# One step more of software pipelining on VectorE in a cross-attention and routed feed-forward kernel, with a new order inside each step

## The diff under test

The loop has one step more (`B + 5`). On VectorE the residual part of a tile (`mixed`) goes from the end of step `i` for `ends(i - 2)` to the beginning of step `i` for `ends(i - 3)`; logits, top values, picks and mask (`routed`) go from `ends(i - 3)` to `ends(i - 4)`, and slots and gates (`ranked`) to `ends(i - 5)`. The row maximum of the scores (`negmax`) goes ahead of the normalization of the context (`ctx_norm`), and the normalized residual (`h_sb`) to the end of the step. TensorE turns x and the context ahead of the probabilities, does the ranks of `ends(i - 5)` between the mix and q, turns `h_sb` two steps later, and its waits on `slot_sum` and `h_t_copied` are for tiles that ended two steps earlier. ScalarE copies x and the context ahead of the probabilities, and does the router's exponentials for `ends(i - 5)`, ahead of the copy of the mix; the copy of the mix stands, as before, ahead of the exponentials of the scores. GpSimd does the residual's statistics first in the step, and the sum of masks and the scatters one and two steps later. The arithmetic is unchanged. In the diff below, the removed lines of VectorE and some of its waits are left out.

```diff
@@ -288,7 +288,7 @@
         MADE = 24
         IDENT_MADE = 4
         LATE = 21
-        STEPS = range(-2, B + 4)
+        STEPS = range(-2, B + 5)
...
-                t = ends(i - 4)
+                t = ends(i - 5)
...
             def step(i):
+                t = ends(i - 3)
+                if t is not None:
+                    s = t % 2
+                    pool.wait_ge(resid_stats, t + 1)
+                    pool.tensor_tensor(rrs[s][:, 0:1], rmv[s][:, 1:2], eps_cols[:, 0:1], ALU.add).then_inc(resid_var, 1)
+                    pool.wait_ge(resid_var, t + 1)
+                    pool.tensor_tensor(rrs[s][:, 1:2], rrs[s][:, 0:1], mhalf[:, 0:1], ALU.pow).then_inc(resid_rstd, 1)
                 b = batch(i + 2)
...
-                t = ends(i - 3)
+                t = ends(i - 4)
...
-                t = ends(i - 2)
-                if t is not None:
-                    s = t % 2
-                    pool.wait_ge(resid_stats, t + 1)
...
-                t = ends(i - 3)
+                t = ends(i - 5)
                 if t is not None:
                     s4 = t % SLOTS
                     pool.wait_ge(slots_made, t + 1)
...
             def step(i):
-                b = batch(i - 2)
-                if b is not None:
-                    s = b % 2
-                    act.wait_ge(probs_transposed, b + 1)
...
                 t = starts(i)
...
-                if b is not None:
                     s = b % 2
-                    act.wait_ge(rowmax_made, b + 1)
+                    act.wait_ge(probs_transposed, b + 1)
...
+                        act.wait_ge(mix_made, b - 1)
+                    act.activation(probs_t[s][:, 0:2, :], probs_ps[:, 0:2 * LQ].rearrange("p (t q) -> p t q", q=LQ), ACT.Copy)
+                    act.activation(probs_t[s][0:KT[2], 2, :], probs_ps[0:KT[2], 2 * LQ:3 * LQ],
+                                   ACT.Copy).then_inc(probs_t_copied, 1)
+                t = ends(i - 5)
                 if t is not None:
                     s, s4 = t % 2, t % SLOTS
...
+                b = batch(i - 2)
+                if b is not None:
+                    act.wait_ge(mix_made, b + 1)
...
+                b = batch(i - 1)
+                if b is not None:
+                    s = b % 2
+                    act.wait_ge(rowmax_made, b + 1)
...
+                t = ends(i - 5)
+                if t is not None:
                     act.wait_ge(h_transposed, t + 1)
                     act.activation(tok[:, :, cut(t)], h_ps.rearrange("p (c q) -> p c q", c=2), ACT.Copy).then_inc(h_t_copied, 1)
+                t = ends(i - 4)
+                if t is not None:
+                    act.wait_ge(top_vals, t + 1)
...
             def step(i):
                 new, met, rated = batch(i + 2), batch(i + 1), batch(i - 1)
                 new_x, met_x = starts(i + 2), starts(i + 1)
-                mixed, routed, gated = ends(i - 2), ends(i - 3), ends(i - 4)
+                mixed, routed, ranked = ends(i - 3), ends(i - 4), ends(i - 5)
                 if new is not None:
...
                     for k in range(3):
                         ins = dve.bn_stats(c6[new % 2][:, k, :], c_sb[new % SLOTS][:, k, :])
                     ins.then_inc(ctx_stat6, 1)
...
+                if mixed is not None:
+                    m2, m4 = mixed % 2, mixed % SLOTS
+                    dve.wait_ge(attn_made, mixed + 1)
+                    dve.reciprocal(rinv[m2][:, :], attn_ps[:, D1:D1 + 1]).then_inc(rinv_made, 1)
...
+                    dve.tensor_scalar(x_part[m2][:, :], attn_ps[:, RB:RB + NE], x_dev[:, mixed % 8:mixed % 8 + 1], None,
+                                      ALU.mult).then_inc(x_part_made, 1)
                 if routed is not None:
                     r2, r4 = routed % 2, routed % SLOTS
                     dve.wait_ge(resid_rstd, routed + 1)
...
                         dve.wait_ge(meta_made, routed - 1)
                     dve.scalar_tensor_tensor(rec[r2][:, 0:NE], logit_part[r2][:, :], rrs[r2][:, 1:2], br_s[:, :], ALU.mult,
                                              ALU.add).then_inc(logit_sum, 1)
...
+                if mixed is not None:
...
+                    dve.scalar_tensor_tensor(resid[m4][:, :], attn_ps[:, 0:D1], rinv[m2][:, 0:1], x_sb[mixed % 8], ALU.mult,
+                                             ALU.add).then_inc(resid_made, 1)
...
+                    dve.scalar_tensor_tensor(logit_part[m2][:, :], attn_ps[:, RA:RA + NE], rinv[m2][:, 0:1], x_part[m2][:, :],
+                                             ALU.mult, ALU.add).then_inc(parts_read, 1)
                 if routed is not None:
...
                     dve.max(rec[r2][:, NE:NE + 8], rec[r2][:, 0:NE]).then_inc(top_vals, 1)
+                if mixed is not None:
...
+                    dve.bn_stats(r6[m2][:, :], resid[m4][:, :]).then_inc(resid_stat6, 1)
+                if rated is not None:
+                    s = rated % 2
+                    dve.wait_ge(scores_made, rated + 1)
+                    dve.tensor_reduce(negmax[s][:, :], bank[s][0:LQ, 0:LK], AX.X, ALU.max, negate=True).then_inc(rowmax_made, 1)
+                if mixed is not None:
...
+                    dve.bn_aggr(rmv[m2][:, :], r6[m2][:, :]).then_inc(resid_stats, 1)
                 if routed is not None:
...
+                    dve.max_index(idx8[r2][:, :], rec[r2][:, NE:NE + 8], rec[r2][:, 0:NE]).then_inc(top_idx, 1)
                 if met is not None:
                     s, s4 = met % 2, met % SLOTS
                     dve.wait_ge(ctx_rstd, met + 1)
...
                                                 rs[s][:, 1, k:k + 1], ALU.subtract, ALU.mult)
                     ins.then_inc(ctx_norm, 1)
                 if routed is not None:
...
+                    dve.tensor_copy(h_sb[r4][:, WHO:WHO + TOP], idx8[r2][:, 0:TOP]).then_inc(idx_float, 1)
+                if ranked is not None:
+                    k2, k4 = ranked % 2, ranked % SLOTS
+                    dve.wait_ge(rank_made, ranked + 1)
+                    dve.tensor_tensor(slotf[k2][:, :], rank_ps, iota_slot[:, :], ALU.add).then_inc(slot_sum, 1)
                 if met_x is not None:
                     s = met % 2
                     if met_x >= 2:
...
                     dve.tensor_scalar(z1[met_x % 2], x_sb[met_x % 8], mv[s][:, 3, 0:1], rs[s][:, 1, 3:4],
                                       ALU.subtract, ALU.mult).then_inc(x_norm, 1)
                 if routed is not None:
...
                     dve.tensor_tensor(picks[r2][:, :, :], iota_e[:, :].unsqueeze(1).to_broadcast([P, TOP, NE]),
                                       h_sb[r4][:, WHO:WHO + TOP].unsqueeze(2).to_broadcast([P, TOP, NE]),
                                       ALU.is_equal).then_inc(picks_made, 1)
+                if ranked is not None:
...
+                    dve.tensor_tensor(slotp[k2][:, :, :], picks[k2][:, :, :],
+                                      slotf[k2][:, :].unsqueeze(1).to_broadcast([P, TOP, NE]),
+                                      ALU.mult).then_inc(slot_picks, 1)
+                if new_x is not None:
...
+                    dve.bn_stats(x6[new_x % 2][:, :], x_sb[new_x % 8]).then_inc(x_stat6, 1)
+                if routed is not None:
...
+                        dve.tensor_reduce(mask[r2][:, :], picks[r2][:, :, :].rearrange("p k e -> p e k"), AX.X,
+                                          ALU.add).then_inc(mask_made, 1)
+                if ranked is not None:
...
+                        dve.tensor_reduce(slot[k4][:, :], slotp[k2][:, :, :], AX.X, ALU.add).then_inc(slots_made, 1)
                 if new is not None:
                     n2 = new % 2
...
                     for k in range(3):
                         ins = dve.bn_aggr(mv[n2][:, k, :], c6[n2][:, k, :])
                     ins.then_inc(ctx_stats, 1)
+                if ranked is not None:
+                    dve.wait_ge(meta_made, ranked + 1)
+                    dve.reciprocal(rsum[k2][:, :], h_sb[k4][:, SUM:SUM + 1]).then_inc(rsum_made, 1)
                 if routed is not None:
...
+                    dve.tensor_scalar(h_sb[r4][:, 0:D1], resid[r4][:, :], rmv[r2][:, 0:1], rrs[r2][:, 1:2], ALU.subtract,
+                                      ALU.mult).then_inc(h_made, 1)
+                if ranked is not None:
...
+                    dve.scalar_tensor_tensor(gates_all[:, ranked, 0:NE], exps[k2][:, :], rsum[k2][:, 0:1], mask[k2][:, :],
+                                             ALU.mult, ALU.mult).then_inc(gates_made, 1)
...
@@ -1063,22 +1064,22 @@
 
             pe.wait_ge(fold_q_ready, 1)
             def step(i):
+                if i > 0 and starts(i) is not None:
+                    turn_x(starts(i))
+                if i > 0 and batch(i) is not None:
+                    turn_ctx(i)
                 b = batch(i - 2)
                 if b is not None:
                     s = b % 2
                     pe.wait_ge(probs_made, b + 1)
                     if b >= 1:
```

(120 more changed lines are left out.)

57 lines of the change are left out of this document (2 added, 55 removed).

## The program it belongs to

```python
x = x + xattn(_layernorm(x), ctx_768)       # x (32, 100, 256), ctx (32, 361, 192)
x = x + ffn(_layernorm(x))

def xattn(modality1, modality2, ...):
    x1 = layernorm(modality1, ln1_g, ln1_b)
    x2 = layernorm(modality2, ln2_g, ln2_b)
    q = x1 @ Wq + bq
    k = x2 @ Wk + bk
    v = x2 @ Wv + bv
    scores = jnp.einsum('bqe,bke->bqk', q, k) * scaling
    attn = jax.nn.softmax(scores, axis=-1)
    ctx = jnp.einsum('bqk,bke->bqe', attn, v)
    return ctx @ Wo + bo

def ffn(x, ...):                             # E = 31 experts, K = 3 picks for each token
    shared = _gelu(x @ ws1 + bs1) @ ws2 + bs2
    aff = jax.nn.softmax(x @ Wr + br, axis=-1)
    vals, idx = jax.lax.top_k(aff, K)
    gates = jnp.sum(jax.nn.one_hot(idx, E, dtype=x.dtype) * vals[..., None], axis=-2)
    # for each expert: acc + g * (gelu(x @ W1 + B1) @ W2 + B2)
    return shared + routed + x
```

## Baseline

| | before |
|---|---|
| median of 3 runs | 520.27 us (519.37 to 523.24) |
| the profiled execution | 520.24 us, span 518.6 us |
| TensorE busy | 465.6 us (90%) |
| VectorE busy | 360.3 us (69%) |
| ScalarE busy | 248.9 us (48%) |
| GpSimd busy | 324.4 us (63%) |
| granted TensorE clock, mean of the span | 0.985 |
| HBM traffic | 97.55 MB, mean 188 GB/s |

### One profiled run, no edit

One profiled execution on the slowest core, in us unless ns is written; L12 is line 12 of the kernel. 1 busy time (PEld: TensorE's weight loads), 2 busy tenths in 40 slices (PEclk: granted clock), 3 DMA queues, 4 the chain that ended last, 5 costly groups with the idle time before them and its releaser, 6 DMA issues.

```text
span 518.6 us, 13609 instructions
## 1 busy us (share of the span) xinstructions
PE 465.6 (90%) x3168; PEld 403.3 (78%) x3168; DVE 360.3 (69%) x1614; ACT 248.9 (48%) x823; POOL 324.4 (63%) x382
## 2 busy tenths in 40 slices
PE   8798887898878898878799999999999999999992
PEld 8586666677656676657699888889999999989892
DVE  4949798787987779674557666666667666662684
ACT  1445554555564555646345444445554545553220
POOL 3325768475775758656058888888887887775000
PEclk9999999989998999999999999999999999999997
DMA  7655757666664993459359999998888998885999
GB/s 231 173 154 183 244 183 225 206 189 218 201 210 138 329 284 124 149 166 345 89 117 184 182 175 189 188 149 138 137 136 136 141 140 139 130 128 61 347 348 318
DMA packets 81152, 97.55 MB, mean 188 GB/s; under 512 B 9201, under 2 KB 65906, under 8 KB 81074
## 3 DMA queue, kind: packets, MB, share of 16 engines
q1 hardware_dynamic: 60786, 70.79, 45.3%
q0 software_dynamic: 19248, 25.40, 29.9%
q10 hardware_dynamic: 1040, 0.48, 0.4%
HBM read 54.91 MB, written 41.73 MB: 186 GB/s over the span
## 4 chain that ended last, share of the span: by engine, by line
PE 63%; DVE 15%; SPq 4%; POOL 4%; issue 4%; DMA 3%; ACT 1%; DVEq 0%; POOLq 0%; ACTq 0%
PE bank L1244 18%; PE bank L1255 17%; PE bank L1233 4%; DVE w_all L760 3%; PE bank L1101 2%; PE bank L1089 2%; PE bank L1090 2%; PE bank L1126 2%; PE bank L1104 2%; PE bank L1076 2%; PE bank L1125 2%; DMA w_all<-sum 2%; POOL rrs L544 2%; SPq L464 1%; POOL expert_rows_in L552 1%
## 5 line engine op out<-in xcount | busy, mean ns | idle before, releaser
L574 POOL DMA_INDIRECT sum<-y_sb,token x105 | 166.8, 1589 | 56.8 <-issue 26.0
L672 ACT ACTIVATE up<-bank,b_all 128x128 f32<-128x128 f32 x260 | 81.1, 363 | 103.3 <-PE bank L1244 49.0
L1244 PE MATMUL bank<-xtt,w1b 128*128 128x128 f32 x840 | 111.3, 275 | 0.3 <-ACT xtt L698 0.3
L1255 PE MATMUL bank<-w_all,up 128*128 x420 | 108.9, 382 | 0.3 <-issue 0.3
L1244 PEld LDWEIGHTS bank<-xtt,w1b 128*128 128x128 f32 x840 | 102.1, 192 | 0.9 <-ACT xtt L698 0.5
L967 DVE TENSOR_SCALAR y_sb<-bank,gate,inverse 128x256 f32<-128x256 f32 x105 | 57.1, 544 | 55.6 <-PE bank L1255 29.1
L552 POOL DMA_INDIRECT expert_rows_in<-xt,slot x75 | 79.1, 1054 | 23.3 <-issue 22.1
L1255 PEld LDWEIGHTS bank<-w_all,up 128*128 128x128 f32 x420 | 71.7, 191 | 6.2 <-issue 0.7
L959 DVE COPY w1b<-w_all 128x512 f32 x105 | 48.4, 461 | 17.9 <-issue 6.5
L698 ACT ACTIVATE xtt<-bank 128x256 f32<-128x256 f32 x105 | 40.1, 383 | 40.9 <-PE bank L1233 20.6
L1233 PE MATMUL bank<-ident,xt 128*128 128x128 f32 x210 | 40.3, 274 | 0.7 <-DMA xt<-expert_rows_in 0.5
(11 more groups left out here) (198 smaller groups left out, 936.9 us busy)
## 6 DMA issues: line engine op xcount, KB each, us to landing
xt<-expert_rows_in SPq DMA_DIRECT2D x105, 132.0 KB
w_all<-in_w SPq DMA_DIRECT2D x47, 256.0 KB, 3.8
w_all<-in_ctx SPq DMA_DIRECT2D x32, 288.0 KB
w_all<-sum SPq DMA_DIRECT2D x15, 384.0 KB, 7.2
sum<-pad_rows SPq DMA_DIRECT2D x1, 3328.0 KB
w_all<-in_x SPq DMA_DIRECT2D x25, 128.0 KB, 3.5
sum<-y_sb SPq DMA_DIRECT2D x25, 128.0 KB
sum<-xt SPq DMA_DIRECT2D x25, 128.0 KB
```

The costliest lines, as they stand in the source:

```text
L574: pool.indirect_dma_start(sums[s], bass.IndirectOffsetOnAxis(ap=token[sx][:, 0:1], axis=0), y_sb[sx][:, :], None, compute_op=ALU.add).then ...
L672: ins = act.activation(up[s][:, m * P:m * P + P], up_ps[s][:, m * P:m * P + P], ACT.Gelu, bias=b1_all[:, e, m:m + 1].rearrange("p o n -> p ...
L1244: mm = pe.matmul(up_ps[s][:, m * P:m * P + P], w[:, c * INTER + m * P:c * INTER + m * P + P], xtt[s][:, c * P:c * P + P], start=(c == 0), ...
L1255: mm = pe.matmul(down_ps[s], up[s][:, m * P:m * P + P], w, start=(m == 0), stop=(m == 1))
```

## Forecast, written ahead of the run

No engine was taken as full in the attention stage; a TensorE-VectorE loop inside each step bound it. The sum was 520.3 - 13 (shorter steps) + 3.5 (drain), about 511 us, between 503 and 521 us.

## On the chip

Change in run time: -1.2%.

The changed kernel takes 516.62 us, median of 10 runs (510.95 to 518.29), against 522.36 us for the kernel before in runs beside it. The medians are 5.7 us apart. The ratio, taken of the means, is 0.9875, 95% interval 0.9833 to 0.9917, which is 6.5 us of 522.36.

A forecast was written before the change was run, and what follows sets the result against it.

The forecast's parts named there:

- The mechanism: Attention stage: reading mask, rank and attention product a step later removes in-step waits; TensorE's two are 15.7 of 130 us.
- 31 times 0.42 is 13 us: Attention loop: about half the 25 us of TensorE waits comes back, each step falling from 6.67 to about 6.25 us.
- The drain: Loop's end, before the table: later masks and slots, and last sums behind GpSimd's scatters, cost an estimated 3 to 4 us.
- busy work stays the same: Attention steps: work stays at about 5.6 us a step on TensorE and 5.4 us on VectorE.
- The other side: Attention loop: GpSimd's statistics behind three scatters cost 6 us, plus 4 us drain: 530 us; slower by over 1%, chance 0.11.

## Review

### Why the prediction was right, and where a term was off

**The mechanism: right for TensorE's waits, and shown.** The prediction had a loop between VectorE and TensorE inside a step: mask, then rank, then slots, then TensorE's next step; with the pieces a step later, nobody would wait for them. From 23 to 232 us TensorE waited 13.1 us for the slots and 10.2 us for the mask in the kernel before. In the change both waits are gone, and TensorE's idle time up to the expert stage fell from 39.7 to 29.8 us. That is the main cause of the 1.25% that was gained. With the later steps kept and x, the context, their copies and the row maximum put back in their old places, both waits stayed gone and the kernel took 516.3 us, ratio 0.990 (0.987 to 0.994) to the kernel before.

Two readings of the code inside it were wrong. The prediction said that the rank is read a step later, but TensorE makes the rank of `ends(i - 5)` in the step in which VectorE reads it, and VectorE's wait for it did not fall (6.4 us before, 7.6 after). It also said that TensorE's wait is for the slots of older tiles. They are older, but VectorE makes them two steps later too, so they are still those of its last step. As the code stands, what can take this wait away is the place of the rank: its mask is a step old, so the rank is done between the mix and q and no longer at the end of TensorE's step, and VectorE adds up the slots in the middle of its own. No run moved the rank alone.

**What the prediction left out: the order.** It put the whole gain down to the later steps. The new order alone, with no step moved, took 511.9 us, ratio 0.983 (0.977 to 0.990). Turning x and the context ahead of the probabilities hides the wait on the slots: with the row maximum alone put first, that wait stayed at 13.0 us and the kernel at 519.7 against 520.0 us, and with the turns ahead as well it was gone. So the two halves are two cures for one wait. They are worth about 0.010 and 0.017 of the time alone and 0.0125 together, and the change is not faster than the new order alone. Only with x turned behind the probabilities did both together come out lower (0.974), with an interval that still overlaps. That the forecast held is in part luck, since the edit carried this second cure. The change does need the early row maximum: with it put back late the changed kernel took 522.9 us, because TensorE's step then waited 23.7 us for ScalarE, which waited for the row maximum, which stood behind VectorE's wait for the rank.

**The size of the gain in the loop: the term that was mis-sized.** "31 times 0.42 is 13 us" measured 6.6 us in the profiled executions: the steps run from 23.2 to 223.5 us instead of 230.1. The ratio's 6.5 us with 3.2 us of drain in them put it at an estimated 9.7 us; the profiled execution of the change was 2.0 us above its median and that of the kernel before 2.1 us below. What held it down is told best by TensorE's idle and busy time from 20 us to the first product of the expert stage, one profiled execution of each kernel:

| kernel | ratio to before | idle, us | busy, us | granted clock | last turn of the probabilities to expert stage, us |
|---|---|---|---|---|---|
| before | 1 | 39.7 | 198.8 | 0.98 | 28.4 |
| new order alone | 0.983 | 34.6 | 196.2 | 0.99 | 28.0 |
| later steps alone | 0.990 | 27.6 | 206.5 | 0.94 | 31.3 |
| the change | 0.9875 | 29.8 | 205.3 | 0.93 | 31.6 |
| the change, row maximum late | 1.003 | 36.4 | 208.4 | 0.93 | 31.4 |
| the change, copy of q ahead of the exponentials | 0.980 | 29.9 | 197.6 | 0.97 | 31.3 |
| the change, x turned behind the probabilities | 0.974 | 28.2 | 197.4 | 0.98 | 32.7 |

- Busy time. The prediction said that busy work stays the same. The matmuls do, but at a clock of 0.93 instead of 0.98 they took 6.5 us more, two thirds of the idle time that came back. This trace is the change's slowest execution. Over all its executions the mean clock was 0.970, and 0.978 over the 32 of the kernel before that stand beside the other runs; by the slope given below that is an estimated 2.3 us.
- A new wait. TensorE's step now begins with x's turn, which writes to the PSUM bank that also holds q, and so waits for ScalarE's copy of q, 14.7 us from 23 to 232 us. With x turned behind the probabilities the wait was 3.8 us and the kernel took 507.8 us, ratio 0.974 (0.966 to 0.981). The idle time there is only 1.6 us less, as 8.2 us of wait went to the mix. The Trainium skill, "PSUM — Partial Sum Buffer", section "PSUM bank collisions raise a hardware error", says that TensorE and ScalarE may not access one bank within the same partition at the same time. No run here shows it, since none took this wait out or put x and q in different banks.

**The drain: right in size.** 3 to 4 us were put against the gain. From the last turn of the probabilities to the expert stage's first product it took 28.4 us before, 28.0 with the new order alone, 31.3 with the later steps alone and 31.6 in the change: 3.2 us, all from the later steps. The reason given, sums that wait behind GpSimd's scatters, is not seen: the chain that ended last has no row of GpSimd between 222 and 256 us.

**The other side: did not occur.** The fear was that GpSimd would hold the statistics behind its scatters and cost 0.2 us in every step. VectorE's waits in the changed kernel name the scores, the rank and the attention product, and none on GpSimd of any size; GpSimd's own wait for the residual's statistics fell from 9.2 to 3.8 us between 60 and 190 us.

The total came out at 516.6 us, inside the range of 503 to 521 us, and at a ratio of 0.9875 where 511 of 520.3 us would be 0.982. The gain's interval reaches from 0.8 to 1.7%, so "faster by over 1%" is likely and not certain.

What stays open is how the 9 us between the change and the kernel with x turned behind the probabilities divide into waits and clock. A fit with one slope to all timed executions of all kernels here gives 2.9 us (standard error 0.4) for 0.01 of mean granted clock. At equal clock the two differ by about 7 us, while their two traces put most of the difference on busy time. By the same fit the new order alone, the later steps alone and the change are within 1 us of each other at equal clock. The fit is a correlation, since no run set the clock by itself.

### What to carry to other kernels

When two engines wait on each other inside one step of a software pipeline, moving a piece a step later and moving independent work in front of the wait are two cures for one wait, and their gains do not add up: try the order alone first, as it has no drain to pay (3.2 us here). After either, look at what the first instruction of the new step waits for, and follow it back through in-order engines: an early consumer needs every instruction that stands in front of its producer to be early too. Count TensorE's idle and busy time apart, since matmuls take longer where the clock has fallen (1.41 against 0.77 us for one product of the scores), and here it fell at 11 of 12 waits of over 2 us.

### What the runs showed of the hardware

**Long waits and the granted clock.** TensorE's clock in the changed kernel was at one of its two levels at any time (1.0 or 0.5 of full speed, 2.4 or 1.2 GHz). The Trainium skill, "TensorE: Matmul & The Clock Gate", section "What's actually happening", calls it binary, and the trace agrees. The start of one low stretch, on TensorE:

```profile
140.56 0.38 PE L1144 MATMUL bank<-ident,xt 128*128 128x128 f32 x2
143.83 0.66 PE L1024 MATMUL bank<-ident,w_all 128*128 128x128 f32 x2 [2.89 <-ACT tok L657]
144.28 0.42 PE L1034 MATMUL bank<-ident,w_all 128*128 128x128 f32 x1
```

and the busy time around three of its five low stretches behind 20 us (columns as in the first table of stretches):

```profile
84.00:92.00 8.00, 8.00 (x37) 6.61 (x36) 4.43 (x24) 3.69 (x14) 4.10 (x6) 0.57 0.70 221
142.00:154.00 12.00, 10.17 (x42) 8.51 (x43) 5.84 (x30) 4.95 (x18) 6.68 (x11) 0.57 0.57 194
204.00:208.00 4.00, 3.71 (x15) 2.98 (x16) 0.17 (x1) 2.65 (x12) 3.22 (x5) 0.57 0.29 99
```

After a wait of 2.89 us the turn of 128 by 128 at line 1034 took 0.42 us, where it took 0.27 at full clock, and the kernel stayed low for about 10 us. The stretches at 84 and 204 us came behind waits of 2.38 and 2.32 us at the same line; waits there of about 1.2 and 1.5 us (at 118.8 and 105.8 us) were followed by no fall. TensorE was busy 85 to 100% of the time around them, so they cost time directly.

This order in time holds often, and not always. From 20 to 232 us in the eight traces of this case TensorE waited twelve times for over 2 us at once, and at eleven of them the clock fell during the wait or within 2 us behind it. The exception is in the changed kernel with the copy of q ahead of the exponentials, where the clock stayed at full speed until 139 us:

```profile
82.03 0.41 PE L1024 MATMUL bank<-ident,w_all 128*128 128x128 f32 x2 [2.85 <-ACT tok L650]
```

And in the kernel before the clock fell at 103.4 and at 164.8 us around short waits only, at 103.4 us behind waits of 0.48 and 0.91 us and in one of 0.38:

```profile
100.62 0.80 PE L1125 MATMUL bank<-fold_o,tok 128*128 128x319 f32 x2 [0.48 <-ACT tok L631]
...
103.09 0.19 PE L1141 MATMUL bank<-mask,tri 128*128 128x31 bf16 x1 [0.91 <-DVE mask L805]
...
103.67 0.74 PE L1076 MATMUL bank<-ident,w_all 100*128 100x100 f32 x3 [0.38 <-DVE slotf L816]
```

while waits of 1.40 and 0.82 us at 56 us in the same trace were followed by none. So the longest wait does not decide it alone. That waits cause the falls is read from the order in time; no run forced it.

**The modelled end of a matmul can be early.** ScalarE's copy of q behind the exponentials:

```profile
140.02 0.56 ACT L650 ACTIVATE w_all<-bank,negmax 100x361 f32<-100x361 f32 x1
142.88 0.46 ACT L656 ACTIVATE tok<-bank,qs 128x128 f32<-128x128 f32 x1 [2.31 <-remote]
```

The copy (line 656) waits only for q's product, whose modelled end lies at 140.72 us, yet it began at 142.88, and the view put the wait down to "remote". The semaphore of that product was raised at 142.86 us in the trace's own record of updates. So it seems that TensorE was held up for about 2 us where its rows show idle time. In the changed kernel the semaphore of q's product came over 0.4 us late ten times between 62 and 202 us, 13.7 us in all, and such late semaphores stand in the trace of the kernel before too. The Trainium skill, "Perfetto Trace Analysis", section "Summary: the profiler window per engine type", calls TensorE's reported end an estimate, and this trace agrees, by 2.1 us here. What held it up is not known. Most of the 14.7 us of "wait for the copy of q" can then be this delay, which a change of ScalarE's order does not remove. The 13.9 us that stayed when the copy was moved ahead of the exponentials fit that.
